# First-layer products and scores in three half-precision parts, with mask copies of block 0 on ScalarE

**Profile.** One profiled execution on the slowest core, in us unless ns is written; L12 is line 12 of the kernel. 1 busy time (PEld: TensorE's weight loads), 2 busy tenths in 40 slices (PEclk: granted clock), 3 DMA queues, 4 the chain that ended last, 5 costly groups with the idle time before them and its releaser, 6 DMA issues.

```text
span 1803.3 us, 48748 instructions
## 1 busy us (share of the span) xinstructions
PE 1746.9 (97%) x20864; PEld 1324.7 (73%) x20864; DVE 1510.1 (84%) x1888; ACT 1185.1 (66%) x1451; POOL 51.1 (3%) x83
## 2 busy tenths in 40 slices
PE   7999899999999999999999999999999899999998
PEld 4444469999999999999999999984444344444443
DVE  6797469999999999999999999976675766777764
ACT  5434379999989999899999999967776110011000
POOL 0023100000000000000000000000000000000000
PEclk9999999999999999999999999999999999999999
DMA  8598426545475555665553663315554434444320
GB/s 283 190 304 286 142 85 237 186 162 172 159 273 164 172 168 172 211 226 163 179 162 86 214 187 112 100 31 190 178 186 134 130 96 113 116 116 116 105 76 29
DMA packets 190898, 289.06 MB, mean 160 GB/s; under 512 B 80376, under 2 KB 113400, under 8 KB 181592
## 3 DMA queue, kind: packets, MB, share of 16 engines
q1 hardware_dynamic: 172728, 244.62, 43.3%
q0 software_dynamic: 9360, 34.87, 5.7%
q10 hardware_dynamic: 8720, 8.41, 1.4%
HBM read 219.50 MB, written 68.35 MB: 160 GB/s over the span
## 4 chain that ended last, share of the span: by engine, by line
PE 87%; DVE 8%; issue 2%; ACT 2%; DMA 0%; DVEq 0%; ACTq 0%; SPq 0%
PE PS L1014 49%; PE PS L1354 22%; PE PS L1292 5%; PE PS L684 5%; PE PS L668 2%; PE PS L261 2%; PE PS L205 1%; DVE arena L913 1%; DVE arena L919 1%; DVE arena L194 1%; DVE region L1072 1%; DVE arena L1191 1%; PE PS L659 1%; PE PS L256 1%; PE PS L1280 1%
## 5 line engine op out<-in xcount | busy, mean ns | idle before, releaser
L1014 PE MATMUL PS<-arena 128*128 128x130 f16 (+1 forms) x16384 | 941.5, 220 | 9.9 <-issue 5.1
L1014 PEld LDWEIGHTS PS<-arena 128*128 128x128 fp8e4 x16384 | 933.5, 98 | 11.2 <-issue 11.2
L839 ACT ACTIVATE arena<-arena,bias_j 128x1024 fp8e4<-128x1024 f32 x768 | 808.5, 1143 | 7.3 <-DVE arena L913 6.0
L913 DVE TENSOR_TENSOR arena<-arena,region 128x1024 int32<-128x1024 int32 x256 | 312.4, 1220 | 24.0 <-ACT arena L839 10.1
L919 DVE TENSOR_TENSOR arena<-arena,region 128x1024 int32<-128x1024 int32 x256 | 312.3, 1220 | 0.0
L1469 ACT ACTIVATE region<-PS 128x512 f32<-128x512 f32 x64 | 38.2, 597 | 354.1 <-PE PS L1354 354.1
L1354 PE MATMUL PS<-arena,fused 128*128 128x512 f16 x1024 | 223.6, 379 | 0.0
L897 DVE TENSOR_SCALAR arena<-arena,negd_j 128x1024 uint8<-128x1024 f32 x256 | 191.7, 749 | 0.0
L1354 PEld LDWEIGHTS PS<-arena,fused 128*128 128x128 fp8e4 x1024 | 100.2, 98 | 120.8
L1354 PE MATMUL PS<-arena,region 128*128 128x512 f16 x768 | 171.2, 383 | 5.8 <-DVE region L1403 5.8
L1292 PE MATMUL PS<-fused,region 128*128 128x512 f16 x768 | 170.8, 379 | 0.3 <-ACT region L1225 0.3
(11 more groups left out here) (150 smaller groups left out, 1168.6 us busy)
## 6 DMA issues: line engine op xcount, KB each, us to landing
arena<-vals_dram SPq DMA_DIRECT2D x256, 272.0 KB, 3.4
arena<-in_adj_dram SPq DMA_DIRECT2D x64, 1024.0 KB, 5.6
vals_dram<-arena POOLq DMA_DIRECT2D x32, 544.0 KB, 5.2
arena<-s_rows_dram SPq DMA_DIRECT2D x32, 512.0 KB, 4.6
maskT_dram<-region SPq DMA_DIRECT2D x8, 2048.0 KB, 11.4
region<-maskT_dram SPq DMA_DIRECT2D x16, 1024.0 KB, 9.9
region<-x_self_dram POOLq DMA_DIRECT2D x32, 512.0 KB, 5.0
attn_dram<-arena SPq DMA_DIRECT2D x32, 256.0 KB, 5.3
```

The costliest lines, as they stand in the source:

```text
L839: last = nc.scalar.activation(stp[:, n % SRING, j, :].bitcast(FP8), srow[:, r % 2, :], ACT.Relu, bias=bias_j[:, h, t:t + 1], scale=BIG, sa ...
L913: nc.vector.tensor_tensor(words(mp[:, n % RING]), words(stp[:, n % SRING]), mask_words(b, g), ALU.bitwise_and).then_inc(mp_ready, 1)
L1014: last = nc.tensor.matmul(PS[:, k, o:o + n], branch[:, g % RING, j, q // 2 * P:(q // 2 + 1) * P].bitcast(FP8), vt[:, t, v:v + n], start=fi ...
```

**Timings so far.**

| | before |
|---|---|
| median of the runs | 1800.96 us |
| time of the profiled execution | 1805.71 us |
| its span | 1803.3 us |
| PE busy | 1746.9 us, 97% of the span |
| DVE busy | 1510.1 us, 84% |
| ACT busy | 1185.1 us, 66% |
| granted TensorE clock, mean | 0.989 of full |
| L684 PE, first of its three shapes | 128 instructions, 55.3 us busy |
| L1354 PE, 128x512 float16 | 1024 instructions, 223.6 us busy |
| DVE busy from 50 to 60 us | 6.84 us |

**Task.**

```python
h = relu(layernorm(x))                       # layer 0
hw = (h @ W.T).reshape(n, 8, 64)
e = leaky_relu(e_src[:, None, :] + e_dst[None, :, :], 0.2)   # e_src, e_dst: hw times a_src, a_dst
alpha = softmax(where(mask, e, -inf), axis=1)
x = x + einsum('ijh,jhd->ihd', alpha, hw)
h = relu(layernorm(x))                       # layer 1
agg = mask @ h / deg
out = concat([h @ W_self + b_self, agg @ W_nb + b_nb]) @ W_comb + b_comb
x = x + relu(out)
```

**Change tried.** The transposed tile is kept as two float16 parts (high by ScalarE, low by a VectorE subtraction from PSUM), as are `WT` and `Wa`. Products and scores are three float16 matmuls for each chunk (high x high, high x low, low x high). For the scores the transposed tile is the stationary operand and `Wa` streams 16 columns, so the result has nodes on partitions; the scores of sources alone are then transposed for the store of rows. The four-bank rotation of the transposes waits for VectorE's subtraction. The values' two VectorE operations are one with broadcasts, the Newton step has one link fewer, and the packed masks of block 0 are copied by ScalarE, two for each three tiles of values, with the casts spread alike.

```diff
+            def low(t):
+
+                dve.wait_ge(h0T_ready, t + 1)
+                nc.vector.tensor_tensor(xp(t)[:, 1, :], PS[:, B_T + t % 4, :], xp(t)[:, 0, :], ALU.subtract).then_inc(h0L_ready, 1)
...
+            def weights_out(k0, n):
...
+                nc.vector.tensor_scalar(WT[:, k0:k0 + 2, 0, :], bank, WSCALE, None, ALU.mult).then_inc(w_high, 1)
+                dve.wait_ge(w_high, n + 1)
+                nc.vector.scalar_tensor_tensor(out=WT[:, k0:k0 + 2, 1, :], in0=bank, scalar=WSCALE, in1=WT[:, k0:k0 + 2, 0, :],
+                                               op0=ALU.mult, op1=ALU.subtract).then_inc(w_copied, 1)
...
-            for b in range(3, NX):
+            for t in range(4):
+                low(t)
+            for b in range(2, NX):
                 statistics(b)
                 coefficients(b)
-                scores_out(b - 3)
+                for t in range(4 * b - 4, 4 * b):
+                    low(t)
+            for t in range(NT - 4, NT):
+                low(t)
...
+            cast(dve, 0)
+            dve.wait_ge(sT_ps, 1)
+            nc.vector.tensor_scalar(d_s[:], PS[:, B_S, :].rearrange("p (t h) -> p t h", t=NT), 1.0 / (HSCALE * WSCALE), None,
+                                    ALU.mult).then_inc(ds_ready, 1)
...
+            nc.vector.tensor_copy(s_cols, s_v).then_inc(ds_ready, 1)
...
+            cast(dve, 1)
+            dve.wait_ge(ds_ps, 1)
+            nc.vector.tensor_copy(s_T, PS[:, B_ST, 0:2 * P]).then_inc(sT_ready, 1)
...
-                for s in range(2):
-                    last = nc.vector.tensor_tensor(val[:, t % 2].rearrange("p (h s d) -> p h s d", h=H, s=2)[:, :, s, :],
-                                                   PS[:, B_H + t % NH, :].rearrange("p (h d) -> p h d", h=H),
-                                                   bpm[:, t, :, s:s + 1].to_broadcast([P, H, D]), ALU.mult)
-                last.then_inc(val_ready, 1)
+                nc.vector.tensor_tensor(val[:, t % 2].rearrange("p (h s d) -> p h s d", h=H, s=2),
+                                        PS[:, B_H + t % NH, :].rearrange("p (h d) -> p h d", h=H).unsqueeze(2).to_broadcast([P, H, 2, D]),
+                                        bpm[:, t].unsqueeze(3).to_broadcast([P, H, 2, D]), ALU.mult).then_inc(val_ready, 1)
...
             for t in range(NT):
                 value(t)
-                if t < 2 * (KB - MA) - 4:
-                    stage(2 * MA + 4 + t)
-                    if 2 * MA + 6 + t < 2 * KB:
-                        cast(dve, 2 * MA + 6 + t)
+                if t % 3 < 2 and t // 3 + 1 < KB:
+                    cast(dve, 2 * (t // 3 + 1) + t % 3)
...
             for t in range(NT):
                 high(t)
+                if t % 3 < 2 and t // 3 < KB:
+                    n = 2 * (t // 3) + t % 3
+                    act.wait_ge(packed, n + 1)
+                    dst, src = packed_words(n)
+                    nc.scalar.activation(dst, src, ACT.Copy).then_inc(stage_ready, 1)
...
                 if t >= 4:
-                    pe.wait_ge(h0T_ready, t - 3)
+                    pe.wait_ge(h0L_ready, t - 3)
...
+            def scores(t):
+                pe.wait_ge(h0L_ready, t + 1)
                 for k in range(FC):
-                    last = nc.tensor.matmul(PS[0:2 * H, B_S + q % 2, :], Wa[:, k, :], rows[:, :, k * P:(k + 1) * P],
-                                            start=k == 0, stop=k == FC - 1)
-                last.then_inc(sT_ps, 1)
+                    for hp, wp in ((0, 0), (0, 1), (1, 0)):
+                        last = nc.tensor.matmul(PS[:, B_S, t * 2 * H:(t + 1) * 2 * H], xp(t)[:, hp, k * P:(k + 1) * P], Wa[:, k, wp, :],
+                                                start=t == 0 and k == 0 and hp == wp, stop=k == FC - 1 and hp == 1, skip_group_check=True)
+                if t == NT - 1:
+                    last.then_inc(sT_ps, 1)
...
                 for k in range(FC):
-                    last = nc.tensor.matmul(PS[:, B_H + t % NH, :], xt(t)[:, k * P:(k + 1) * P], WT[:, k, :],
-                                            start=k == 0, stop=k == FC - 1)
+                    for hp, wp in ((0, 0), (0, 1), (1, 0)):
+                        last = nc.tensor.matmul(PS[:, B_H + t % NH, :], xp(t)[:, hp, k * P:(k + 1) * P], WT[:, k, wp, :],
+                                                start=k == 0 and hp == wp, stop=k == FC - 1 and hp == 1)
...
             for t in range(NT):
                 product(t)
-                if t < 2:
-                    mask_tile(MA + t)
-                elif t % 2 == 0 and t // 2 + 1 < KB - MA:
-                    mask_tile(MA + t // 2 + 1)
+                if t % 3 == 2 and t // 3 < KB:
+                    mask_tile(t // 3)
```

More of the change, by code:

```diff
@@ L73, in build @@
     ident_d = dram("ident_dram", (P, P + 1), F32)
-    s_rows = dram("s_rows_dram", (NB, H, IB), F32)
+    s_rows = dram("s_rows_dram", (H, NB, IB), F32)
     vals = dram("vals_dram", (H, P, NT, VALW), FP16)
@@ L138, in build @@
         TH = HALF // P
-        MA = 2
         mask_out = [sem(f"mask_out{b}") for b in range(NB)]
@@ L221, in load_srow @@
         def load_srow(sp, r):
-            sp.dma_start(srow[:, r % 2, :], s_rows[r // H, r % H].unsqueeze(0).to_broadcast([P, IB])).then_inc(srow_ld[r % 2], 16)
+            sp.dma_start(srow[:, r % 2, :], s_rows[r % H, r // H].unsqueeze(0).to_broadcast([P, IB])).then_inc(srow_ld[r % 2], 16)
         XTr = region[:, NT * F // 2:].rearrange("p (t f) -> p t f", f=F)
@@ L285, in build @@
         parts = carve(4, H, VALW, dt=FP16)
-        WT = carve(FC, F)
+        WT = carve(FC, 2, F, dt=FP16)
         val = carve(2, 2 * F)
@@ L290, in build @@
         bpm = carve(NT, H, 2)
-        Wa = carve(FC, 2 * H)
+        Wa = carve(FC, 2, 2 * H, dt=FP16)
         a_col = carve(2, FC)
@@ L296, in build @@
         red = carve(1)
-        identz = WT[:, 0, 0:P + 1]
+        identz = WT.rearrange("p k s f -> p (k s f)")[:, 0:2 * (P + 1)].bitcast(F32)
         stats = bias_row[:, 0:6 * NT].rearrange("p (t c) -> p t c", c=6)
@@ L307, in build @@
         h0 = val.rearrange("p e (s f) -> p (e s) f", s=2)
-        ds_T = parts.rearrange("p e h v -> p (e h v)").bitcast(F32)[0:2 * H, 0:N]
+        s_flat = parts.rearrange("p e h v -> p (e h v)").bitcast(F32)
+        s_cols, s_T = s_flat[:, 0:H * NT].rearrange("p (h t) -> p h t", h=H), s_flat[:, H * NT:2 * H * NT]
         dc = ac_i[:, :, :, 0]
@@ L315, in xt, with xp @@
             return fused[:, t, :] if t < XT0 else XTr[:, t - XT0, :] if t < XT1 else XTb[:, t - XT1, :]
+        def xp(t):
+            return xt(t).bitcast(FP16).rearrange("p (s f) -> p s f", s=2)
         def xts(t, n):
@@ L328, in build @@
             sem(n) for n in ("dmax_ready", "dall_ready", "small", "exp_done", "den_hi", "den_lo", "scale_set", "bias_set", "row_done"))
-        pad_set, h_ps, val_ready, hi_ready, lo_ready = (sem(n) for n in ("pad_set", "h_ps", "val_ready", "hi_ready", "lo_ready"))
+        pad_set, h_ps, val_ready, hi_ready, lo_ready, h0L_ready, w_high = (
+            sem(n) for n in ("pad_set", "h_ps", "val_ready", "hi_ready", "lo_ready", "h0L_ready", "w_high"))
         b_in, bc_in = (sem(n) for n in ("b_in", "bc_in"))
         NH = 4
-        B_T, B_S, B_DS, B_WA, B_H = 0, 4, 4, 5, 0
+        B_T, B_S, B_ST, B_WA, B_H = 0, 4, 5, 5, 0
         NX = NT // XQ
@@ L360, in first_sync @@
                 load_tiles(b)
-            for n in range(2 * MA + 3):
+            for n in range(3):
                 if n == 2:
@@ L364, in first_sync @@
                 load_half(sp, n)
-            sp.wait_ge(sT_ready, NT // SB)
-            sp.dma_start(s_rows.rearrange("b h i -> h b i"), ds_T[H:2 * H, :].rearrange("h (b i) -> h b i", b=NB)).then_inc(s_out, 16)
-            for n in range(2 * MA + 3, 2 * KB + 2):
+            sp.wait_ge(sT_ready, 1)
+            sp.dma_start(s_rows.rearrange("h b (t c) -> (h b t) c", c=P).rearrange("(a p) c -> p a c", a=2),
+                         s_T.rearrange("p (a c) -> p a c", a=2)).then_inc(s_out, 16)
+            for n in range(3, 2 * KB + 2):
                 load_half(sp, n)
@@ L450, in coefficients @@
                 link(nc.vector.reciprocal(rstd[:, ts], sd[:, ts]))
[L451 to L454, removed]
+                link(nc.vector.tensor_tensor(tmp[:, ts], rstd[:, ts], ve[:, ts], ALU.mult))
+                link(nc.vector.scalar_tensor_tensor(out=tmp[:, ts], in0=tmp[:, ts], scalar=-0.5 * HSCALE, in1=rstd[:, ts],
+                                                    op0=ALU.mult, op1=ALU.mult))
+                link(nc.vector.scalar_tensor_tensor(out=rstd[:, ts], in0=tmp[:, ts], scalar=1.5 * HSCALE, in1=rstd[:, ts],
+                                                    op0=ALU.add, op1=ALU.mult))
                 link(nc.vector.scalar_tensor_tensor(out=nmr[:, ts], in0=mv[:, ts, 0], scalar=-1.0, in1=rstd[:, ts],
                                                     op0=ALU.mult, op1=ALU.mult))
[L458 to L462, removed]
```

(60 more changed lines are left out.)

**After the run.** New time over old: 0.9982, so close to no change.

The changed kernel takes 1798.44 us (median of 20 runs, 1796.31 to 1801.15) against 1801.96 us (20 runs, 1798.19 to 1804.97): a ratio of 0.9982, 95% interval 0.9975 to 0.9989. That is 3.5 us off, less than half of the 8 us that were forecast; the interval leaves no doubt that it is a gain.

What follows compares the result with a forecast made beforehand. VectorE was to replace TensorE as limit of the values, the last value ending near 190 us against 198.47 + 1.30; with 2 to 3 us given back to transfers, net about 8 us: 1793 us, range 1785 to 1802.

Steps and rivals of the forecast that it cites:

- 31 were forecast: Product tiles: three half-precision parts take 2.6 us a tile, 84 us in all against 115, 31 us less TensorE work.
- the last value near 190 us: End of the values stage: last value forecast near 190 us, against 198.47 + 1.30 before.
- The 97 us of VectorE work for the loop: Values loop: VectorE needs about 3.3 us a tile for 21 tiles and 2.45 for 11, 97 us.
- the mask copies: Values stage: mask copies, 0.6 us each, leave VectorE for ScalarE, which was said to have room.
- 6.9 us for four tiles: First stage: a quad of tiles takes about 6.9 us of VectorE, against 6.07 before.
- the 0.8 us that I had added for four tiles: First stage: the rise in a quad's time, forecast as about 6.9 us of VectorE against 6.07 before.
- my 92: Start of the values: first value forecast at about 92 us, against 94.58 before.
- I gave back 2 to 3 us: Values stage: transfers would need 380 GB/s against 308 in the earlier busiest stretch, so 2 to 3 us are lost.
- the base of the subtraction: Whole kernel: net gain of about 8 us, from path against traced rows, giving a forecast of 1793 us.
- the chance of no change: Whole kernel: chance that the time stays the same, put at 0.22.
- The strongest way to the other side: Transposes idle TensorE, its clock falls, adjacency halves arrive late; products end past 205 us, time about 1808; slower 0.11.

**Why the prediction was wrong in its size and right in its direction.**

A gain of 8 us was forecast (1793 us); 3.5 us were measured (1798.44 against 1801.96 us).

**The main cause.** Half-precision parts took 27 us of product work off TensorE (115 to 87.8 us; 31 were forecast), but VectorE became the limit of the loop over the values, and it had no time to give. The loop, from the first value to the end of the last, went from 105.2 us, most of them at TensorE's pace (94.58 to 199.77), to 97.7 us at VectorE's (94.25 to 191.93): 96 us are VectorE's values, rests and casts. With three quarters of 14 casts and of 13 adjacency loads left out, the kernel took 1788.95 us, 9.5 us less; with the loads cut alone, 1799.8 us, no gain; with only the casts cut, 1794.9 us. With the low halves left out, so that a product tile has eight matmuls for twelve, it was 112.7 us from the readout of the scores to the layer-1 weight products, against 112.1 with them. So less work on VectorE shortens the loop, and less on TensorE does not. On the traces the gain adds up from there: the first value starts 0.3 us earlier, the loop is 7.5 us shorter, and the way from the last value to the layer-1 weight products is 1.1 us longer, which makes 6.8 us.

**Right: that VectorE becomes the limit, and where the stage ends.** I put the last value near 190 us; it ended at 191.9. The 97 us of VectorE work for the loop were right within 1 us, and the mask copies, now 10.1 us of ScalarE, found room there.

**Mis-sized: the first stage.** I expected 6.9 us for four tiles from VectorE's busy time, against 6.07 before. It was 8.5 us, since VectorE's statistics and ScalarE's copies and normalisations took turns: in the order of the program the subtractions of a quad wait for copies that ScalarE makes only after the coefficients of the next. With the subtractions one quad later and nothing left out, four tiles took 7.0 to 7.5 us, the scores came out 6.6 us earlier and the time was 1792.72 us, 5.7 us less. With the low halves and their subtractions left out it was 1779.65 us, 18.8 us less. The scores came out 6.0 us later than before the change (82.65 against 76.61 us). Eight times the 0.8 us that I had added for four tiles is about as much, but that is luck: at 7.5 us for four tiles, more than my 6.9, the scores came out at 76.2 us, no later than before. The step behind was sound: from the scores to the first value it took 11.6 us instead of 18.0, with most of the casts and copies out of the way, and the first value started at 94.25 us, 2 us after my 92.

**About right in size, at another place: what the transfers take back.** I gave back 2 to 3 us because the stage would need 380 GB/s, and I took 308 for what the kernel before moved in its busiest stretch. That reading was wrong, as it moved 324 GB/s from 140 to 160 us, and 308 was no ceiling. Up to 158 us, while adjacency is loaded, the transfers cost nothing, though they looked full: ScalarE waited 39.2 us in all for stores of values, but VectorE waited for ScalarE for 0.2 us of this stretch, and three quarters of 13 adjacency loads left out changed nothing. Behind 158 us they did cost something: the chain of waits runs through three stores of 9.50, 7.67 and 6.78 us. From the start of the twelfth value from the end to the layer-1 weight products it took 33.15 us. Eleven tiles at VectorE's 2.47 us, a value of 1.23 and the 1.85 us from the last value to these products in the kernel before are 30.2, so by this estimate the stores cost 2.9 us: 1.9 in the loop and 1.1 before the split of the last value. With 2.4 MB less of weights to load in that stretch the same way took 31.61 us. The trace had 389 GB/s over 36 us (158 to 194 us):

```profile
158.00:194.00 36.00, 25.82 (x149) 12.07 (x148) 32.50 (x27) 19.35 (x31) 13.79 (x16) 0.96 1.03 389
```

The Trainium skill, page "DMA: Bandwidth & Descriptors", section "Where 436 GB/s comes from", takes about 358 GB/s as what binds a transfer between HBM and SBUF. With 389 GB/s in the trace, that figure was no ceiling here.

**The step that failed: the base of the subtraction.** I took 8 us, a distance between my path and rows of one traced execution, off the median. That execution took 1805.71 us, 4.75 us above the median that I subtracted from (1800.96 us). On the traces the path came out near the forecast: the products of the layer-1 weights begin 6.8 us earlier (201.62 to 194.84). On the medians the gain is 3.5 us. The two traced executions differ by 9.4 us (1805.71 and 1796.31); 3.8 us of that is the first one above its median of 1801.96 us, 2.1 us is the second one below its median of 1798.44 us, and 3.5 us are left.

The three traced executions of the kernel before and its variant with fewer bytes took 1804.6 to 1806.3 us against medians of 1802 to 1804, those of the changed kernel and its two variants with fewer bytes 1796.3 to 1800.0 us against medians of 1798.4 to 1799.8. For every variant of the changed kernel the shift of the weight products in the trace and that of the median agree within 2 us; between the kernel before and the changed one they are 3.3 us apart. The kernel before's time goes with TensorE's granted clock: 1805.21 to 1806.75 us in the seven executions with a mean of 0.989 of full, 1797.67 to 1798.53 us in the nine with 0.994, and the traced ones had 0.989 and 0.990. The changed kernel's time does not go with it (0.976 to 0.979). So my rows came from the long, low-clock end of the kernel before's executions. In which part its shorter executions save their time no trace shows, as none of them was traced, and whether the clock is the cause stays open. Both times stood in my own table and should have widened the chance of no change.

**The strongest way to the other side** was that TensorE's clock falls and adjacency halves arrive late, for 1808 us. The clock did fall, to 0.60 of full in the first stage from 0.94, but from 28 to 62 us VectorE and ScalarE fill nearly the whole chain of waits, and from 94 to 158 us the clock was at 1.00. From 74 us to the end of that stage transposes stand in the chain; what the low clock cost there no run shows. No adjacency half held VectorE up.

**What to carry to other kernels.**

When a change takes work off the limiting engine, list what every other engine and the transfers need for the same stage before counting the gain: here the next limits stood at 96 us of VectorE and close behind it the transfers, and 27 us of freed TensorE were worth 7 us of path. A wait counts only where it reaches the limiting engine: of 39.2 us that ScalarE waited for stores, about 3 did. A stage in which no engine is full is a matter of order: find which engine waits for which, and move the operation that ties them by one step. Take a difference of rows off the time of the execution that the rows come from, and compare that time and its granted clock with those of the other executions first.

**What the runs showed of the hardware that was not expected.**

- Two clearings of 128x1536 float32 on GpSimd (1.40 us each) stretched a VectorE cast of 2048 int32 from 1.22 to 3.72 us. The Trainium skill, page "GPSIMD Engine Reference", section "1. Specifications", says that GpSimd's SBUF interfaces are shared with VectorE; this trace agrees, with that number.
- One VectorE operation with broadcasts on both inputs, 1024 results from PSUM, took 1.22 us, where the two operations of 512 that it replaced took 1.29 together (41.4 us for 64): merging saves 0.07 us a tile and little else.
- In the first stage TensorE's work now comes in short pieces with waits between them (38.1 of 60 us busy), and its granted clock was 0.60 of full, so 1.2 GHz for most of the stage; in the kernel before it was busy for 50.6 of 55 us and was granted 0.94. Four float32 transposes took 1.09 us there; sixteen took 1.97 us in a stretch of the kernel before where the clock was 1.00.
- The kernel before takes about 1806 us in executions with a mean granted clock of 0.989 and about 1798 us in those with 0.994; the changed kernel, at 0.976 to 0.979, takes 1796 to 1801 us without such an order.
